# Openings of two attentions: queries stored by part and feature, copied in three transfers, with blocks and first-pass units in turns

## The diff under test

The queries' parts are kept in memory as part, feature within the head, head, row. The order of the six products puts three query parts, then two, then one beside each other, so three transfers into 48, 32 and 16 partitions fill `QS`; the store of a block takes six transfers instead of one. The first quarter of x is loaded before the keys' inputs, and its statistics are taken before the keys are read out of PSUM. The values' projection moves from the front into blocks 2 and 3. A block's projection is cut into two halves, and in blocks 4 to 7 pairs of first-pass units (now 6, 6, 6 and 6) stand before, between and behind the halves. The copies that ScalarE's stream issued in the opening are issued by SyncE's stream, and a few steps on ScalarE, VectorE and GpSimd change places.

```diff
@@ -39,7 +39,8 @@
 KC = D // P
 KM, KR = P, SK - P
 CTX = B * SK
-PAIRS = [(0, 0), (0, 1), (1, 0), (1, 1), (0, 2), (2, 0)]
+PAIRS = [(0, 0), (1, 0), (2, 0), (0, 1), (1, 1), (0, 2)]
+RUNS = [(0, 3), (3, 2), (5, 1)]
...
-        e.wait_ge(loaded, 80)
+        e.wait_ge(loaded, 48)
         for m in range(KC):
             for a in range(2):
-                e.wait_ge(v_taken, 2 * (b - 1))
-            for r, (lo, n) in enumerate(((0, KM), (KM, KR))):
-                for c in range(KC):
-                    mm = e.matmul(PS[0:n, 4 + 2 * (b % 2) + r, 0:D],
-                                  cT[:, c, b * SK + lo:b * SK + lo + n], wv[:, c, :], start=(c == 0),
-                                  stop=(c == KC - 1))
-                mm.then_inc(v_ready, 1)
+
+    def project_values(e, b):
+        if b == 0:
+            e.wait_ge(wv_loaded, 32)
+        else:
+            e.wait_ge(v_taken, 2 * b)
+        for r, (lo, n) in enumerate(((0, KM), (KM, KR))):
+            for c in range(KC):
+                mm = e.matmul(PS[0:n, 6 + r, 0:D], cT[:, c, b * SK + lo:b * SK + lo + n], wv[:, c, :], start=(c == 0),
+                              stop=(c == KC - 1))
+            mm.then_inc(v_ready, 1)
 
...
         e.wait_ge(part2, n + 1)
-        e.dma_start(query_parts.rearrange("c (m p) t -> p (c m) t", p=P)[:, :, n * BLK:(n + 1) * BLK],
-                    parts[:, n % 2].rearrange("p c m t -> p (c m) t")).then_inc(stored[n % 2], 16)
+        for m in range(KC):
+            for c in range(3):
+                e.dma_start(query_parts[c, :, m * 8:(m + 1) * 8, n * BLK:(n + 1) * BLK].rearrange("d h t -> h d t"),
+                            parts[:, n % 2, c, m, :]).then_inc(stored[n % 2], 16)
 
     def wait_stored(e, n):
-        e.wait_ge(stored[n % 2], 16 * (n // 2 + 1))
+        e.wait_ge(stored[n % 2], 96 * (n // 2 + 1))
 
     def measure(e, q):
...
-            e.wait_ge(rest_ready, KC * (n - 1))
-        for m in range(KC):
-            for c in range(KC):
-                mm = e.matmul(src[n % 2][:, m, :], wq[:, c, m * P:(m + 1) * P], xnT[:, n % 2, c, :],
-                              start=(c == 0), stop=(c == KC - 1))
+    def project(e, n, m):
+        if m == 0:
+            if n == 0:
+                e.wait_ge(w_loaded, 32)
+            e.wait_ge(xnT_ready, KC * (n + 1))
+            if n >= 2:
+                e.wait_ge(rest_ready, KC * (n - 1))
+        for c in range(KC):
...
@@ -544,9 +550,8 @@
             return [(n + 1 + v // NU1, v % NU1) for v in units if n + 1 + v // NU1 < NB]
 
         FIRST_UNITS = [(0, v) for v in range(NU1)] + [(1, v) for v in range(LEAD)]
-        AMONG = {4: FIRST_UNITS[0:5], 5: FIRST_UNITS[5:11], 6: FIRST_UNITS[11:17], 7: FIRST_UNITS[17:24]}
-        assert AMONG[NB - 1][-1] == (0, NU1 - 1)
-        AMONG_COUNT = sum(len(units) for units in AMONG.values())
+        AMONG = {4: FIRST_UNITS[0:6], 5: FIRST_UNITS[6:12], 6: FIRST_UNITS[12:18], 7: FIRST_UNITS[18:24]}
...
@@ -572,16 +577,16 @@
                 e.wait_ge(exp_done, G - 2)
 
         def load_first_queries(e, n):
-            for r, (qi, _) in enumerate(PAIRS):
-                e.dma_start(QS[r * DK:(r + 1) * DK, n, :, :],
-                            query_parts[qi].rearrange("(h d) t -> d h t", d=DK)[:, :, bass.ts(n, BLK)]
+            for r, parts in RUNS:
+                e.dma_start(QS[r * DK:(r + parts) * DK, n, :, :],
+                            query_parts[0:parts].rearrange("c d h t -> (c d) h t")[:, :, n * BLK:(n + 1) * BLK]
                             ).then_inc(q_first[n], 16)
 
         def load_queries(e, n, k, g):
-            for r, (qi, _) in enumerate(PAIRS):
...
@@ -609,15 +614,46 @@
 
         @block.sync
         def _(e):
+            def load_output_weights():
+                e.dma_start(wo[:], woT.rearrange("(c p) t -> p c t", p=P)).then_inc(w_loaded, 16)
+                e.dma_start(bos[:], bo.partition_broadcast(P)).then_inc(w_loaded, 16)
+
+            load_x(e, 0, x_loaded[0])
             if with_keys:
-                load_key_inputs(e, *key_inputs)
-            load_x(e, x_loaded)
+                load_for_keys(e, *key_inputs)
             if projected:
                 q_weights(e, *projection)
+            for q in range(1, 4):
+                load_x(e, q, x_loaded[q])
+            if with_keys:
+                load_for_values(e, *key_inputs)
+                store_key_parts(e, 0)
+                e.wait_ge(keys_stored, 48)
+                load_keys(e, 0)
+            else:
+                e.wait_ge(rest_clear, 1)
+                load_mask2(e, 0, 0)
+                e.wait_ge(v_clear, 3)
+                load_values(e, 0)
+            q_store(e, 0)
+            q_wait_stored(e, 0)
+            load_first_queries(e, 0)
+            q_store(e, 1)
+            q_wait_stored(e, 1)
+            load_first_queries(e, 1)
+            q_store(e, 2)
+            load_mask1(e, 1, 1)
+            load_output_weights()
+            q_store(e, 3)
+            load_mask2(e, 0, 1)
             if with_keys:
                 store_values(e)
-                store_key_parts(e, 0)
-            for n in range(NB):
+            q_store(e, 4)
+            if with_keys:
+                e.wait_ge(v_clear, 3)
+                e.wait_ge(values_stored, 16 * 2 * B)
+                load_values(e, 0)
+            for n in range(5, NB):
                 q_store(e, n)
             for n in (NB - 2, NB - 1):
                 q_wait_stored(e, n)
...
@@ -729,11 +765,13 @@
                 split_keys(e)
             for n in range(NB):
                 q_third_part(e, n)
-                if n == 1:
+                if n == 0:
                     convert1(0, 0, 0)
+                if n == 2:
                     convert2(0)
+                if n == 4:
+                    convert1(1, 0, 1)
             spread_values(0)
-            convert1(1, 0, 1)
             if with_keys:
...
@@ -855,27 +893,33 @@
                     mm = e.matmul(Y1[:, D:2 * D], cnT[:, c, :], wo[:, c, :], start=(c == 0), stop=(c == KC - 1))
                 mm.then_inc(o_ready, 1)
 
+            def among(n, place):
+
+                for m, v in AMONG.get(n, [])[2 * place:2 * place + 2]:
+                    pass1(m, v)
+                if with_keys and place < len(VALUES_AMONG.get(n, ())):
+                    project_values(e, VALUES_AMONG[n][place])
+
             if with_keys:
                 project_keys(e)
                 e.wait_ge(keys_taken, 4)
-                e.wait_ge(values_taken, 2 * B)
             q_turn(e, 0)
-            if not projected:
-                q_turn(e, 1)
             for n in range(NB):
+                if with_keys and n == min(AMONG):
+                    e.wait_ge(values_taken, 2 * B)
+                if n + 1 < NB:
+                    q_turn(e, n + 1)
+                among(n, 0)
                 if projected:
-                    e.wait_ge(q_turned, KC * (n + 1))
-                    if n + 1 < NB:
-                        q_turn(e, n + 1)
-                    q_project(e, n)
-                elif n + 2 < NB:
-                    q_turn(e, n + 2)
-                for m, v in AMONG.get(n, []):
-                    pass1(m, v)
+                    q_project(e, n, 0)
+                among(n, 1)
+                if projected:
+                    q_project(e, n, 1)
+                among(n, 2)
             e.wait_ge(q_rest, KC * NB)
+            turn_max(0, 0, 0)
             write_banks()
-            turn_max(0, 0, 0)
-            for m, v in FIRST_UNITS[AMONG_COUNT:]:
+            for m, v in FIRST_UNITS[NU1:]:
                 pass1(m, v)
 
...
@@ -973,42 +1017,30 @@
                     wait_mask(e, G // NU2)
                 e.activation(S2[:, G % 3, :], mask_of(G), ACT.Copy).then_inc(filled, 1)
 
+            e.wait_ge(x_loaded[0], 16)
+            load_mask1(e, 0, 0)
+            if with_keys:
+                e.wait_ge(rest_clear, 1)
+                load_mask2(e, 0, 0)
+            else:
+                load_keys(e, 0)
             q_ln_scalar(e, 0)
             q_normalise(e, 0)
             q_normalise(e, 1)
-            load_mask1(e, 0, 0)
-            e.wait_ge(rest_clear, 1)
-            load_mask2(e, 0, 0)
             if projected:
                 q_context(e, 0)
             for n in range(NB):
+                if projected and n + 1 < NB:
+                    q_context(e, n + 1)
+                if n >= 1:
+                    q_second_part(e, n - 1)
                 if n == 0:
                     q_ln_scalar(e, 1)
-                if n == 2:
-                    q_ln_scalar(e, 2)
                 if n + 2 < NB:
                     q_normalise(e, n + 2)
-                if n >= 1:
-                    q_second_part(e, n - 1)
-                if projected and n + 1 < NB:
-                    q_context(e, n + 1)
+                if n == 1:
+                    q_ln_scalar(e, 2)
                 q_first_part(e, n)
-                if n == 1:
-                    if with_keys:
```

(107 more changed lines are left out.)

15 lines of the change are left out of this document (8 added, 7 removed).

## The program it belongs to

```python
x = x + _L0_xattn_ref(_layernorm(x), ctx, ctx, mask0, w_q, b_q, w_k, b_k, w_v, b_v, w_o, b_o)
x = x + _L0_ffn_ref(_layernorm(x), Wg, W1, W2, W3)      # 8 experts, the best 2 of each row
x = x + _L1_xattn_ref(_layernorm(x), ctx, ctx, mask1, wo_w, wo_b)   # no q, k, v projections; relu on the output
x = x + _L1_ffn_ref(_layernorm(x), w_gate, w_up, w_down)    # 4-bit floating-point quantisation
# inside an attention
scores = jnp.einsum('bhqd,bhkd->bhqk', Q, K)   # scaled and masked
ctx = jnp.einsum('bhqk,bhkd->bhqd', softmax(scores), V)
```

## The kernel as it stood

| | |
|---|---|
| Time, median of 3 runs | 1507.45 us (1504.18 to 1508.1) |
| The profiled execution: its time, its span | 1511.08 us, 1509.3 us |
| Busy share of the span: PE, VectorE (DVE), ScalarE (ACT), GpSimd (POOL) | 83%, 65%, 47%, 35% |
| First attention's first 60 us: PE, VectorE busy | 32.45 us, 24.34 us |
| 60 to 100 us: PE, VectorE busy; DMA engines' share | 22.61 us, 14.38 us; 0.97 |
| 100 to 140 us: PE, VectorE busy; DMA engines' share | 29.19 us, 24.92 us; 0.25 |
| 880 to 920 us (second attention's opening): PE, VectorE busy; DMA engines' share | 7.91 us, 19.94 us; 0.72 |
| 920 to 960 us: PE, VectorE busy; DMA engines' share | 13.69 us, 13.03 us; 0.99 |
| 1000 to 1200 us (its main part): PE, VectorE busy | 195.05 us, 147.95 us |

### Profiler output for the unedited kernel

One profiled execution on the slowest core, in us unless ns is written; L12 is line 12 of the kernel. 1 busy time (PEld: TensorE's weight loads), 2 busy tenths in 40 slices (PEclk: granted clock), 3 DMA queues, 4 the chain that ended last, 5 costly groups with the idle time before them and its releaser, 6 DMA issues. The chain is left out here.

```text
span 1509.3 us, 26701 instructions
## 1 busy us (share of the span) xinstructions
PE 1260.0 (83%) x7248; PEld 926.0 (61%) x7249; DVE 984.7 (65%) x3809; ACT 715.0 (47%) x1321; POOL 529.5 (35%) x545
## 2 busy tenths in 40 slices
PE   4657699996923899999999922599999959999998
PEld 3333355553923788888888812245555448999996
DVE  3357588863568455555555433788888269999995
ACT  1535488885303333233323324288888744444442
POOL 4324244531023355445544422214343402332231
PEclk8867899999557899999999965589999979999998
DMA  6774544300562233333333259534351000000000
GB/s 215 135 143 156 120 103 116 88 28 11 202 240 65 36 49 52 53 49 49 52 49 52 46 143 165 144 96 101 81 117 47 3 1 11 18 19 15 19 18 18
DMA packets 123151, 117.81 MB, mean 78 GB/s; under 512 B 25477, under 2 KB 112429, under 8 KB 123053
## 3 DMA queue, kind: packets, MB, share of 16 engines
q1 hardware_dynamic: 94692, 86.09, 19.8%
q0 software_dynamic: 13824, 18.88, 7.8%
q10 hardware_dynamic: 14536, 11.67, 5.3%
HBM read 78.42 MB, written 37.39 MB: 77 GB/s over the span
## 5 line engine op out<-in xcount | busy, mean ns | idle before, releaser
L1062 DVE CUSTOM_DVE_ANT_0 a_PS<-a_PS,a_raw 128x154 f32<-128x154 f32 x1024 | 291.9, 349 | 74.1 <-PE a_PS L774 71.8
L1029 ACT ACTIVATE a_E<-a_PS 128x512 f32<-128x512 f32 x320 | 188.8, 592 | 58.9 <-PE a_PS L813 36.8
L774 PEld LDWEIGHTS a_PS<-a_K,a_QS 96*128 96x128 bf16 x1024 | 84.1, 103 | 175.7 <-DVE a_rmax L1062 104.0
L774 PE MATMUL a_PS<-a_K,a_QS 96*128 96x154 bf16 x1024 | 143.3, 248 | 52.4 <-DVE a_rmax L1062 36.6
L1654 POOL DMA_INDIRECT acc_dram<-e_y,e_row_out x72 | 114.0, 1583 | 168.9 <-DVE e_y L1788 160.2
L1062 DVE DVE_READ_ACCUMULATOR2_ANT a_rmax<- 128x1 f32 x1024 | 143.8, 140 | 0.0
L1716 PE MATMUL e_yp<-m_W,e_hidT 128*128 x576 | 136.4, 380 | 0.8 <-ACT e_hidT L1751 0.8
L1716 PEld LDWEIGHTS e_yp<-m_W,e_hidT 128*128 128x128 f32 x576 | 103.8, 190 | 12.4 <-issue 1.2
L1697 PE MATMUL e_h<-e_W1high,e_xgT 128*128 x288 | 109.3, 420 | 1.0 <-DVE e_xgT L1774 1.0
L1697 PE MATMUL e_h<-e_W2high,e_xgT 128*128 x288 | 102.6, 397 | 6.8 <-DVE e_W2low L1768 6.8
L1751 ACT ACTIVATE e_hidT<-e_ht 128x512 f32<-128x512 f32 x72 | 43.1, 599 | 129.1 <-PE e_ht L1707 129.1
(11 more groups left out here) (270 smaller groups left out, 2986.9 us busy)
## 6 DMA issues: line engine op xcount, KB each, us to landing
a_QS<-query_parts SPq DMA_DIRECT2D x288, 64.0 KB, 2.4
query_parts<-a_parts SPq DMA_DIRECT2D x16, 768.0 KB, 5.8
a_QS<-query_parts ACTq DMA_DIRECT2D x24, 256.0 KB, 9.6
X<-in_x SPq DMA_DIRECT2D x4, 1024.0 KB, 11.5
W<-in_w1T SPq DMA_DIRECT2D x8, 512.0 KB, 7.6
xn_dram<-r_xn SPq DMA_DIRECT2D x8, 512.0 KB, 3.0
m_W<-in_w2T SPq DMA_DIRECT2D x8, 512.0 KB, 10.1
m_W<-in_w3T SPq DMA_DIRECT2D x8, 512.0 KB, 9.8
```

Source lines behind the costliest of these rows:

```text
L774: mm = e.matmul(S1[:, v % 2, i * SK:(i + 1) * SK], QS[0:ROWS, k, h, t * P:(t + 1) * P], K[0:ROWS, b % 2, h, :], start=(i == 0), stop=True, ...
L1029: e.activation(E[:, g % 2, j + 1, :], S2[:, G % 3, :], ACT.Exp).then_inc(exp_done, 1)
L1062: mx = e.tensor_tensor_reduce(s, s, M1[:, k, t, :], 1.0, -3e38, ALU.add, ALU.max, rmax[:, k, t, h:h + 1])
```

## Measured

Run time went down by 0.74%.

| | before | after |
|---|---|---|
| Time, median | 1507.58 us (1504.18 to 1508.1, 4 runs) | 1494.51 us (1494.03 to 1497.83, 4 runs) |
| Span of the profiled execution | 1509.3 us | 1496.0 us |

The ratio is 0.9926, with a 95% interval of 0.9908 to 0.9945: 13 us faster, where 38 us were forecast.

A forecast was written before the change was run, and what follows sets the result against it. Engines in both attention openings mostly wait for inputs, query copies and each other, so only the openings were counted: 27 us in the first plus 11 in the second, 1507 - 38 = 1469, rounded to 1470 us; 1450 to 1490 in 8 of 10 cases.

The forecast's parts named there:

- the new front of the first attention: First opening: x first and values moved to blocks 2 and 3 start the first turn near 19 us, some 14 us sooner.
- The turns of projections and first-pass units: First opening, blocks 4 to 7: VectorE reduces while PE projects, 2 to 3 us less per block, about 9 in all.
- the 27 us forecast for the opening: First opening: total forecast gain, with bank writes moving from 122.3 us to near 94 to 97 us.
- The copies' rate: Query copies in the openings: if rate grows with partitions written, three transfers take about 7 us, against near 13.5 for six.
- ScalarE's wait: ScalarE's 10.7 us wait for a store queued behind a copy shrinks; with the rest of the first opening's gain, about 4 us.
- named only as a rival: Six-piece stores fall to 115 GB/s, 4.5 us more for each of 16 blocks, ending near 1520 us; slower: 0.04.
- The forecast's own side case, copies that stay slow: Query copies: if only they stay slow, the kernel takes about 1488 us; no separate chance given.
- The second opening: Second attention's opening: forecast 11 us shorter.
- The place forecast for its bank writes: Second opening: bank writes, at 970.9 us before, move to about 958 to 961 us.

## Afterwards

### Why the prediction missed by 25 us

The kernel took 1494.5 us instead of 1507.6 us; forecast were 1470 us, in a range of 1450 to 1490 us. The direction was right. Two terms of the sum failed: the three copies that refill a block's queries were forecast 6.5 us shorter and became about 3 us shorter, and the second opening was forecast 11 us shorter and became 10.3 us longer.

**The main cause of the gain is the new front of the first attention.** x's first quarter is loaded first, and the values' projection (8.1 us of PE) stands behind it. Statistics were forecast near 9 us and the first turn of a block (PE's first transposition) near 19 us, 14 us sooner; measured were 8.1 us and 18.6 us, against 33.2 us before. With only this part put back the kernel took 1509.95 us, a ratio of 1.0001 (0.9982 to 1.0019), and the first attention ended 12.5 us later. What the rest of the change won in the first attention, 10.6 us, it lost again in the second opening. This step was right in mechanism and size.

**The turns of projections and first-pass units: right in size by the traces, but set against the wrong end.** About 9 us were forecast for blocks 4 to 7. From the first to the last of these units (71.8 to 122.5 us before, 56.3 to 98.9 us after) the change saves 8 us; no run changed the turns alone. The last unit ends 23.6 us sooner than before, 3.4 us short of the 27 us forecast for the opening. The forecast took its sum at the bank writes, PE's writes of the first scores that the exponentials read, and placed them at 94 to 97 us; they were found at 102.6 us. That mark had itself moved behind the turning of the maxima. Behind the units more time went: from the last unit to the first exponential 9.8 us pass before and 17.5 us after, as the last block's split and store now come last and the copy of the maxima waits for that store. Issuing that copy ahead of the wait brought the first exponential 3.7 us forward, but not the end of the first attention (329.4 and 329.1 us).

**The copies' rate: this step failed.** The forecast took the rate to grow with the partitions written and put three transfers at about 7 us instead of 13.5 us. From the first issue to the last landing a block's three copies take 12.8 to 13.1 us, where six took 15.7 to 16.3 us before, and 48 partitions are written at 124 to 133 GB/s against 115 GB/s for 16. Nor is it the pitch of the rows: with rows of 9 KB instead of 8 KB the copies took the same time. What limits them stays open. ScalarE's wait for a store behind a copy, which was to shrink from 10.7 us, stayed at 11.4 us. And the form has a price that was named only as a rival: a store in six pieces holds back the copy that waits for it by 6.7 us, a single store by 3.7 us, and while the pieces run the DMA engines' busy share is only 0.4 to 0.5. With the new layout and transfers alone, in the old order, the kernel took 1510.67 us (ratio 1.0017, 0.9997 to 1.0037) and both openings were longer, by 5.0 and 3.9 us. The new order with the old transfers took 1492.45 us, with both openings about 5 us shorter than in the full change. The forecast's own side case, copies that stay slow, was put at about 1488 us; it still counted no loss in the second opening.

**The second opening: the sign was wrong.** Forecast were 11 us less; it became 10.3 us longer (96.4 to 106.7 us). The place forecast for its bank writes, 958 to 961 us, left out the 27 us that the first opening was to gain: by the forecast's own sum it was about 933 us, and they were found at 953.7 us. The second attention has no projections to move behind x, so only copies and waits were left. The old transfers in the new order gave 101.6 us: half of the loss is the order, half the form of the transfers. In the order's half, block 2's store now stands behind the copy of block 1's queries, and ScalarE waits 11.6 us for it; with that store issued first the second opening took 102.8 us. Another 3 us are read from the traces alone: the keys' copies, which stayed on ScalarE's stream in this attention, now stand at its front, ahead of its table load, so that the first normalisation comes 14.3 us after the issue of x's load instead of 11.3 us (before, then after):

```profile
896.38 0.60 ACT L387 ACTIVATE a_xn<-X,a_ln_shift,a_ln_rstd 128x256 f32<-128x256 f32 x1 [1.39 <-DVE a_ln_shift L210]
...
875.63 4.04 ACT L391 ACTIVATE a_xn<-X,a_ln_shift,a_ln_rstd 128x256 f32<-128x256 f32 x8 [1.39 <-DVE a_ln_shift L211]
```

In the form's half, 1.5 us are there by the bank writes; the other 3.6 us are PE's longer wait for the maxima behind the last store (6.4 us with six stores, 2.8 us with one).

**Not foreseen: the first attention's main part is 7 us shorter.** Its end follows the issue of block 2's copies, which stand behind GpSimd's split of the context. These copies come 21.4 us sooner: block 7's last part is ready on GpSimd 18 us sooner (104.1 for 122.2 us), and a mask conversion of 2.4 us no longer stands ahead of the split. No run moved this chain alone, so it rests on eight traces that agree on it within 2.3 us.

The account is -23.1 us up to the end of the first attention (forecast about -27), +10.3 us in the second opening (forecast -11), and about -0.5 us elsewhere: -13.3 us of span. Four of the missing 25 us are in the first attention and 21 in the second opening. That the first attention comes so near its forecast is luck: at the first exponential only 15.9 of the 27 us were there, and 7.2 us came from the main part, for which nothing was forecast.

### What to carry to other kernels

Ask for each transfer in a chain what waits for it: three copies that write more partitions landed 2.5 us sooner than six in the same new order, while the six stores that the layout asked for cost 3.0 us where a copy waited for a store alone and 1.8 us where the store ran behind copies. Where one stream issues stores and copies in order, place a store that an engine will wait for ahead of a long copy, and look at the next block too, as the wait moves there. Before summing a gain, take a mark behind the stage that the change cannot reorder: a wait for later data (here block 2's queries) can decide what an earlier finish is worth.

### What the runs showed of the hardware

Copies from device memory of 1 KB pieces into 16 partitions ran at about 115 GB/s, into 48 partitions at 124 to 133 GB/s, while a single store of 1 KB pieces out of 128 partitions peaked at 334 to 339 GB/s. With rows of 9 KB instead of 8 KB in device memory the three copies of a block took as long. Six stores of 128 KB each ran at 150 to 175 GB/s while they were issued, about 0.64 us apart (3.83 us for six), and at 191 to 193 GB/s once all were issued, with the DMA engines' busy share at 0.5, while a single store of the same 768 KB ran at 337 GB/s with a share of 0.9. A stretch of 530 us with the same instructions took 526.8 to 534.2 us in different executions, so a difference of a few microseconds between two spans says little until it is found in the stage that was changed.
